# Two one-hot products of 32 rows side by side, and ScalarE's expert casts behind the third group's exp

## The chip, the cores and the metric

One Trainium2 chip, 8 cores. Every core runs the same program on its own batch element, a sequence of 128 rows of 256 features, with a copy of all weights read by each core for itself; the cores don't talk to each other. The metric is the device time of the slowest core in microseconds (us). A difference of 2% is about what a measurement of this kernel can tell from no change.

## The reference

A decoder layer: attention with block-scaled weights, a recurrence in place of cross-attention, and a mixture of experts.

```python
# attention, 16 heads of 128; weights are codes times one scale per block of 32 rows
w = codes * jnp.repeat(scales, 32, axis=0)          # q, k, v: (256, 2048); o: (2048, 256)
q, k, v = (xn @ w + b for ...)                       # xn = layernorm(x)
attn = softmax(q @ k.T / sqrt(128)); x = x + (attn @ v) @ wo + bo
# recurrence over time (wkv), keys = layernorm(x), values = ctx
x = x + wkv(time_decay, time_first, layernorm(x), ctx)
# experts: one shared and 7 routed, the best 3 of each row, gated
x = x + sum_e silu(xn @ W1[e]) * (xn @ Wg[e]) @ W2[e] * weight_e
```

## The kernel before

**Weights.** All weights come in 28 chunks of 512 KB ([128, 1024] f32), issued by SyncE in a fixed order into a ring of 14 tiles `w_st`. Chunks 0 to 15 (list `LOADS`) are the attention's: for each of four groups of four heads one chunk of Q, K, V and O; a pair such as (3, V) names group (counted from 0) and matrix. Chunks 16 to 27 are the experts' ("expert chunk" 0 to 11). The DMA into a ring tile waits until the tile's old chunk is used up (`block.sync`).

**Scales.** A chunk's scales are 8 rows of 512 numbers. TensorE spreads them over blocks of 32 partitions with two products per chunk (`spread_scales`, L696): a one-hot matrix `spread` [128, 128] against `sc` [128, 512] gives a PSUM bank for each half of the chunk. VectorE then multiplies codes by scales in place, one half after the other (`scale`, L483). `sc` holds the rounded (high) parts of 64 scale rows in the first 64 partitions and what rounding left (low parts) in the other 64, so one product over 128 rows adds both. The banks are mostly the same two (`bc_ps`), so a pair of products waits for the scaling before it.

**High and low parts.** V chunks and expert chunks are used in two parts: ScalarE casts the chunk to its high part (`high_part`, L355, tiles `w_s..h`), GpSimd subtracts to get the low part (`low_part`, L287, tiles `w_s..l`). Slots 0 to 3 of the names are the V chunks of the groups, slots 4 to 11 the expert chunks 0 to 7; expert chunks 8 to 11 use slots 0 to 3 again.

**Order.** Every engine runs a written-out order and waits on semaphores; an engine never passes a wait. A group on TensorE is: Q projection, pair for (g, V), K projection, pair for (g-1, O), transposes of the probabilities, output projection of group g-2, pair for (g+1, Q), scores, attention times V of group g-1, pair for (g+1, K), V projection. The softmax of a group goes VectorE `nmx` (L501), ScalarE exp (`softmax_exp`, L366), VectorE `rinv` and `probs` (L511, L517), and only then does VectorE take the next group's `queries` and `scale`. ScalarE's order in the attention is the loop that the diff changes. `HIGH_*` say how many expert chunks ScalarE has cast at four points (within the third group, before the last group's exp, before the keys, before the experts), and `LOW_*` how many GpSimd has subtracted (before the last V chunk, before the keys' layernorm, before the experts' layernorm). The inverse root of each layernorm (`rstd`, L282) runs on GpSimd between them.

Of the kernel before, what the change touches and what calls it, by code (L numbers as in the profile page):

```python
# [26 lines left out]
LOADS = [(0, Q), (0, K), (0, V), (1, Q), (1, K)]  # L27
# [12 lines left out]


UP_AT, DOWN_AT = (0, 1, 2, 3, 5, 6, 8, 9), (4, 7, 10, 11)
HIGH_G2, HIGH_G3, HIGH_KEYS, HIGH_X3 = 4, 7, 8, 12
LOW_V3, LOW_X2, LOW_Y = 4, 6, 7


HIGHS = (0, 1, 2, *(NG + l for l in range(HIGH_G2)), 3, *(NG + l for l in range(HIGH_G2, NFFN)))
# [6 lines left out]

WARM_START, WARM_X1, WARM_X2, WARM_KEYS = 8, 10, 9, 20
EPS = 1e-5
SPREAD_0 = 3 * SCALE_ROWS
SCALE = float(DH) ** -0.5

C_BQ, C_BK, C_BV, C_DECAY, C_FIRST, C_GATE = 0, NH, 2 * NH, 3 * NH, 3 * NH + KT, 3 * NH + 2 * KT  # L60
# [26 lines left out]
def decoder_layer(nc, x_in, ctx_in, weights, scales, consts, rows, out):  # L87
    with ExitStack() as stack:
        def sb(name, shape, dt=F32):
            return stack.enter_context(nc.sbuf_tensor(name, shape, dt))  # L90
# [13 lines left out]
        cst = sb("cst", [P, C_ALL])  # L104
        row = sb("row", [P, R_ALL])
        ident = sb("ident", [P, P])
        spread = sb("spread", [P, P // 2, BLK], F32R)
        sc_raw = [sb(f"sc_raw{i}", [P, HALF]) for i in range(2)]
        sc = [sb(f"sc{i}", [P, HALF], F32R) for i in range(2)]

# [36 lines left out]
        we = sb("we", [P, NE])  # L147
        th = [sb(f"th{i}", [P, D]) for i in range(2)]
        h = [sb(f"h{i}", [P, D]) for i in range(HS)]

        flat_hT = [spread[:, 16 + 8 * i:24 + 8 * i, :].rearrange("p a b -> p (a b)") for i in range(2 * HS)]
        hT = [[tiles(t) for t in flat_hT[2 * i:2 * i + 2]] for i in range(HS)]

        bc_ps = [bank(f"bc_ps{i}") for i in range(2)]
# [15 lines left out]
        w_ld = [sem(f"w_ld{i}") for i in range(STAGE)]  # L170
        stored = sem("stored")

        pool_cst, spread_first, spread_rest, sc_hi, sc_lo, sc_lo1, wexp_s, dec_s, u_s, pads, decay_p = (sem(n) for n in (
            "pool_cst", "spread_first", "spread_rest", "sc_hi", "sc_lo", "sc_lo1", "wexp_s", "dec_s", "u_s", "pads",
            "decay_p"))
# [102 lines left out]
        def _(pool):  # L278
# [10 lines left out]
            def low_parts(a, b):  # L289
                for l in range(a, b):  # L290
# [10 lines left out]
                               pattern=[[1, NE], [-1, NE]], channel_multiplier=0).then_inc(pool_cst, 1)  # L301
            rstd_of(0)


            pool.wait_ge(ln_x, 1)
            pool.tensor_tensor(spread[:, SPREAD_0:], spread_over(ident[:, SPREAD_0:P // 2], BLK),
                               spread_over(ident[:, P // 2 + SPREAD_0:], BLK), ALU.add).then_inc(spread_rest, 1)

            pool.memset(centre[:, 1], -1.0 / D)
            pool.tensor_scalar(centre[:, 0], ident[:], -1.0 / D, None, ALU.add).then_inc(centre_s, 1)  # L310
            for t in (past_e, past_ev, decay):
# [9 lines left out]
            low_part(0)  # L321
            pool.wait_ge(row_ld, 16)
            pool.tensor_tensor(x[:], x[:], row[:, R_BO:R_BO + D], ALU.add).then_inc(x_bo, 1)
            u = slice(P // 2, P)
            pool.wait_ge(sc_hi, 2)
            pool.wait_ge(x_bo, 1)
            pool.tensor_tensor(sc[1][u], sc_raw[1][u], sc[1][u].bitcast(F32), ALU.subtract).then_inc(sc_lo1, 1)
            pool.wait_ge(sc_lo1, 1)
            low_part(1)
            low_part(2)  # L330
            low_parts(0, LOW_V3)
# [15 lines left out]
        def _(act):  # L347
# [49 lines left out]
            for g in range(NG):  # L397
                if g:
                    high_part(g)
                    copy_pT(g - 1)  # L400
                if g == 2:
                    high_parts(0, HIGH_G2)
                if g == NG - 1:
                    high_parts(HIGH_G2, HIGH_G3)
                softmax_exp(g)
                copy_v(g)
            copy_pT(NG - 1)
            copy_pT(NG)
            high_parts(HIGH_G3, HIGH_KEYS)
# [7 lines left out]
            for ct in range(KT):  # L417
                a = act.activation(past_e[:, ct, 1:SEG], keys_ps[:, ct], ACT.Exp, bias=u_past[:, ct:ct + 1])
# [3 lines left out]
            for ct in range(KT):  # L422
                a = act.activation(own_e[:, ct, 1:S], keys_ps[:, ct, 1:S], ACT.Exp, bias=u_own[:, ct:ct + 1])
# [27 lines left out]
        def _(dve):  # L451
            sub, mult, add = ALU.subtract, ALU.mult, ALU.add
# [66 lines left out]
            def outputs(n):  # L519
# [6 lines left out]
                dve.tensor_tensor(oT[g % 2][:, some], o, bias, add).then_inc(o_done, 1)  # L526

            dve.wait_ge(pool_cst, 4)
            dve.tensor_tensor(spread[:, 0:SPREAD_0], spread_over(ident[:, 0:SPREAD_0], BLK),
                              spread_over(ident[:, P // 2:P // 2 + SPREAD_0], BLK), add).then_inc(spread_first, 1)  # L530
            dve.wait_ge(x_ld, 16)
            layernorm(0, x[:], lambda: None, low_scales)
            scale(0, Q)
# [125 lines left out]
        def _(pe):  # L659
# [21 lines left out]
                return mm  # L681

            def spread_scales(g, m):
                c, n = load_of(g, m), P // BLK
                if c > 2:
                    pe.wait_ge(spread_rest, 1)
                    if c >= TABLE:
                        pe.wait_ge(sc_lo1, 1)

                    banks = spread_banks(c)  # L690
                    last = max(b for b in range(c) if any(old is new for old in spread_banks(b) for new in banks))
                    scaled(pe, *LOADS[last])
                for k in range(2):
                    at = c % TABLE * SCALE_ROWS + k * n
                    lhs = spread[:, at:at + n, :].rearrange("p a b -> p (a b)")
                    pe.matmul(spread_banks(c)[k][:], lhs, sc[c // TABLE][:], start=True,  # L696
                              stop=True).then_inc(bc_psum, 1)

            def project_T(g, m, ps, ready, used):

# [238 lines left out]
```

## Time and profile before

| | |
|---|---|
| median of 3 runs (lowest to highest) | 98.38 us (97.47 to 100.15) |
| the profiled execution | 98.61 us |
| its slowest core, 2: first to last instruction | 96.5 us |
| the other cores | 90.6 to 95.6 us |
| TensorE busy | 84.4 us, 87% |
| VectorE, ScalarE, GpSimd busy | 57.8, 39.0, 48.0 us |
| the 26 recorded one-hot products, L696 | 10.3 us busy |
| DMA | 15.85 MB, mean 164 GB/s |

What a run's time has beyond the slowest core's span is 98.61 - 96.5 = 2.11 us. Busy times say how much work an engine has, not what sets the end: TensorE is nearly always busy but for one stretch in the middle, and what it waits for there has to be followed through the other engines' orders.

### The profile page before, as it was taken

The numbers are of one execution on the slowest core, as the hardware profiler recorded it, in microseconds if no ns is written. First come the engines' busy times: TensorE is split into PE (matmuls) and PEld (weight loads), VectorE is DVE, ScalarE is ACT, GpSimd is POOL, SyncE is SP. The second block draws the span as 40 slices with busy tenths as digits, with TensorE's granted clock in tenths as the row PEclk, the third lists the DMA queues.
The fourth block names the chain that finished last, engine by engine and source line by source line (L and its number), as shares of the span: only waits on it lengthen the run. The fifth ranks groups of instructions, "written<-read, shape, count | busy, mean of one in ns | idle before, by whom it ended". The sixth has DMA issues, their size and how long they took to land.

```text
span 96.5 us, 1465 instructions; the slowest of 8 cores (90.6 to 96.5 us)
## 1 busy us (share of the span) xinstructions
PE 84.4 (87%) x501; PEld 73.7 (76%) x501; DVE 57.8 (60%) x126; ACT 39.0 (40%) x91; POOL 48.0 (50%) x42
## 2 busy tenths in 40 slices
PE   2999969998899999993059998999999989999990
PEld 2989958897689989893048894986888867888980
DVE  3345298689795878700783077325983599556731
ACT  6200306254253240487446745602982342424320
POOL 4039505461900072099988990002960999991000
PEclk9999999999999999999955599999999999999999
DMA  1969995999999999999600089500000000000001
GB/s 20 243 156 323 266 287 108 230 347 343 359 322 316 348 306 341 372 333 350 245 17 0 3 248 409 212 7 0 0 0 0 0 0 0 0 7 0 0 0 54
DMA packets 5046, 15.85 MB, mean 164 GB/s; under 512 B 688, under 2 KB 1200, under 8 KB 5040
## 3 DMA queue, kind: packets, MB, share of 16 engines
q1 hardware_dynamic: 5040, 15.77, 51.3%
q8 instruction: 4, 0.07, 0.3%
q14 instruction: 2, 0.02, 0.1%
HBM read 15.64 MB, written 0.13 MB: 163 GB/s over the span
## 4 chain that ended last, share of the span: by engine, by line
PE 38%; DMA 27%; DVE 14%; issue 6%; POOL 6%; ACT 4%; SPq 2%; DVEq 0%; ACTq 0%; POOLq 0%
DMA w_st<-weights 27%; PE w_ps L752 6%; PE w_ps L673 6%; PE bc_ps L760 5%; DVE w_st L483 4%; PE q_ps L673 3%; PE bc_ps L673 3%; POOL w_s0l L287 2%; POOL w_s1l L287 2%; PE q_ps L709 2%; ACT s_ps L366 2%; PE bc_ps L696 1%; PE k_ps L673 1%; DVE qT L489 1%; PE t_ps L742 1%
## 5 line engine op out<-in xcount | busy, mean ns | idle before, releaser
L483 DVE TENSOR_TENSOR w_st<-w_st,bc_ps 128x512 f32<-128x512 f32 x26 | 16.6, 682 | 3.7 <-PE bc_ps L696 2.2
L696 PE MATMUL bc_ps<-sc,spread 128*128 128x512 f32 x26 | 10.3, 479 | 5.8 <-DVE w_st L483 5.8
L752 PE MATMUL w_ps<-w_st,oT 128*128 128x256 f32 x32 | 9.6, 443 | 0.0
L696 PEld LDWEIGHTS bc_ps<-sc,spread 128*128 128x128 f32 x26 | 4.4, 209 | 6.6 <-issue 6.6
L282 POOL TENSOR_TENSOR rstd<-veps,mhalf 128x1 f32<-128x1 f32 x3 | 1.7, 560 | 14.7 <-DVE veps L461 14.7
L709 PEld LDWEIGHTS k_ps<-xnf,w_st 128*128 128x128 f32 x64 | 7.7, 191 | 1.4 <-DVE w_st L483 1.2
L709 PE MATMUL k_ps<-xnf,w_st 128*128 128x128 f32 x64 | 7.9, 276 | 1.0 <-DVE w_st L483 1.0
L287 POOL TENSOR_TENSOR w_s2l<-w_st,w_s2h 128x1024 fp32r<-128x1024 f32 x2 | 4.8, 2379 | 7.8 <-ACT w_s2h L355 7.8
L709 PEld LDWEIGHTS q_ps<-xnf,w_st 128*128 128x128 f32 x64 | 7.8, 192 | 0.4
L709 PE MATMUL q_ps<-xnf,w_st 128*128 128x128 f32 x64 | 7.8, 275 | 0.0
L752 PEld LDWEIGHTS w_ps<-w_st,oT 128*128 128x128 f32 x32 | 6.8, 227 | 1.0
L366 ACT ACTIVATE s_ps<-s_ps,nmx 128x128 f32<-128x128 f32 x14 | 4.7, 339 | 7.0 <-DVE nmx L501 5.0
L760 PE MATMUL bc_ps<-sc,spread 128*128 128x512 f32 x29 | 7.2, 400 | 0.0
L287 POOL TENSOR_TENSOR w_s0l<-w_st,w_s0h 128x1024 fp32r<-128x1024 f32 x2 | 4.8, 2394 | 4.4 <-ACT w_s0h L355 4.4
L760 PEld LDWEIGHTS bc_ps<-sc,spread 128*128 128x128 f32 x29 | 5.4, 188 | 1.1
L287 POOL TENSOR_TENSOR w_s1l<-w_st,w_s1h 128x1024 fp32r<-128x1024 f32 x2 | 4.8, 2380 | 2.2 <-ACT w_s1h L355 2.2
L764 PE MATMUL bc_ps<-ident 128*128 128x128 f32 x16 | 3.8, 431 | 1.7 <-POOL ident L297 1.7
L287 POOL TENSOR_TENSOR w_s3l<-w_st,w_s3h 128x1024 fp32r<-128x1024 f32 x2 | 4.8, 2380 | 0.2 <-ACT w_s3h L355 0.2
L764 PEld LDWEIGHTS bc_ps<-ident 128*128 128x128 f32 x16 | 3.5, 331 | 1.7 <-POOL ident L297 1.7
L511 DVE RECIPROCAL rinv<-rsum 128x4 f32<-128x4 f32 (+1 forms) x5 | 0.8, 169 | 6.5 <-ACT s_ps L366 6.5
L726 PEld LDWEIGHTS s_ps<-kT,qT 128*128 128x128 f32 x28 | 4.2, 209 | 0.4
L287 POOL TENSOR_TENSOR w_s4l<-w_st,w_s4h 128x1024 fp32r<-128x1024 f32 x1 | 2.4, 2371 | 4.0 <-ACT w_s4h L355 4.0
(259 smaller groups left out, 205.0 us busy)
## 6 DMA issues: line engine op xcount, KB each, us to landing
w_st<-weights SPq DMA_DIRECT2D x28, 512.0 KB, 15.2
sc_raw<-scales SPq DMA_DIRECT2D x2, 256.0 KB, 6.7
row<-rows SPq DMA_DIRECT2D x1, 135.0 KB, 13.8
x<-x_in SPq DMA_DIRECT2D x1, 128.0 KB, 2.8
ctxT<-ctx_in SPq DMA_DIRECT2D x1, 128.0 KB, 18.4
out<-x SPq DMA_DIRECT2D x1, 128.0 KB, 1.7
cst<-consts SPq DMA_DIRECT2D x1, 33.0 KB, 7.0
```

Of the source, the lines that this page charges most:

```text
L282: pool.tensor_tensor(rstd[:], veps[:], mhalf[:], ALU.pow).then_inc(ln_rs, 1)
L287: pool.tensor_tensor(lo[:], whole(i)[:], hi[:].bitcast(F32), ALU.subtract).then_inc(w_lo, 1)
L366: a = act.activation(at, at, ACT.Exp, bias=nmx[:, i:i + 1], accum_out=rsum[:, i:i + 1])
L483: dve.tensor_tensor(half, half, spread_banks(c)[k][:], mult).then_inc(row_mul, 1)
L489: dve.scalar_tensor_tensor(qT[:], heads(q_ps[:]), SCALE, bias, mult, add).then_inc(q_done, 1)
L673: mm = pe.matmul(out_, l[a], r[b], start=start and n == i == 0, stop=stop and n == len(passes) - 1 and i == len(pairs) - 1)
L696: pe.matmul(spread_banks(c)[k][:], lhs, sc[c // TABLE][:], start=True, stop=True).then_inc(bc_psum, 1)
L709: mm = pe.matmul(ps[:, i * S:(i + 1) * S], w[:, at:at + DH], xnf[:, kt], start=kt == 0, stop=kt == KT - 1)
L726: mm = pe.matmul(scores_at(g, i), qT[:, i], kT[:, i], start=True, stop=True)
L752: mm = pe.matmul(w_ps[:, 0:D], oT[g % 2][:, i], w[:, at[i]:at[i] + D], start=False, stop=g == NG - 1 and i == GH - 1)
L760: pe.matmul(bc_ps[1][:], lhs, sc[0][:], start=True, stop=True)
L764: pe.matmul(bc_ps[1][:, 0:P], ident[:], ident[:], start=True, stop=True)
```

## The change

1. `spread_scales`: scale rows lie in four strips of 32 partitions, 16 high rows and 16 copies for the low parts each. The two products of a chunk read one strip each (strips 0 and 1 for even chunks, 2 and 3 for odd), with a `tile_position` of their own, 32 rows instead of 128. The host lays the scales out so.
2. `spread` shrinks from [128, 2048] to [128, 512]: VectorE builds it with two reductions and a copy, and GpSimd's part of it (L306, 1280 columns) goes. The experts' `hT` tiles, which lay in `spread`, get tiles of their own.
3. Low parts of scales: on VectorE one operation with a per-partition factor `low_row` (0 or -1) on all 128 partitions; on GpSimd for the second half of the chunks a multiplication and an addition on 128 partitions in place of one subtraction on 64.
4. ScalarE: the first expert casts move behind the third group's exp and copy of V, and the numbers `HIGH_*`, `LOW_*` change.

```diff
-HIGH_G2, HIGH_G3, HIGH_KEYS, HIGH_X3 = 4, 7, 8, 12
-LOW_V3, LOW_X2, LOW_Y = 4, 6, 7
+HIGH_G2, HIGH_G3, HIGH_KEYS, HIGH_X3 = 3, 5, 8, 11
+LOW_V3, LOW_X2, LOW_Y = 2, 5, 7
...
-            pool.wait_ge(ln_x, 1)
-            pool.tensor_tensor(spread[:, SPREAD_0:], spread_over(ident[:, SPREAD_0:P // 2], BLK),
-                               spread_over(ident[:, P // 2 + SPREAD_0:], BLK), ALU.add).then_inc(spread_rest, 1)
...
-            pool.tensor_tensor(sc[1][u], sc_raw[1][u], sc[1][u].bitcast(F32), ALU.subtract).then_inc(sc_lo1, 1)
-            pool.wait_ge(sc_lo1, 1)
+            pool.tensor_tensor(sc[1][:], sc[1][:].bitcast(F32), spread_over(low_row[:], HALF)[:, 0],
+                               ALU.mult).then_inc(sc_masked, 1)
+            pool.wait_ge(sc_masked, 1)
+            pool.tensor_tensor(sc[1][:], sc_raw[1][:], sc[1][:].bitcast(F32), ALU.add).then_inc(sc_lo, 1)
...
                     copy_pT(g - 1)
-                if g == 2:
-                    high_parts(0, HIGH_G2)
                 if g == NG - 1:
                     high_parts(HIGH_G2, HIGH_G3)
                 softmax_exp(g)
                 copy_v(g)
+                if g == 2:
+                    high_parts(0, HIGH_G2)
...
-                dve.tensor_tensor(sc[0][u], sc_raw[0][u], sc[0][u].bitcast(F32), sub).then_inc(sc_lo, 1)
+                dve.scalar_tensor_tensor(sc[0][:], sc[0][:].bitcast(F32), low_row[:], sc_raw[0][:], mult,
+                                         add).then_inc(sc_lo, 1)
...
-            dve.tensor_tensor(spread[:, 0:SPREAD_0], spread_over(ident[:, 0:SPREAD_0], BLK),
-                              spread_over(ident[:, P // 2:P // 2 + SPREAD_0], BLK), add).then_inc(spread_first, 1)
+            dve.tensor_reduce(once[:], ident.rearrange("p (i j) -> p j i", j=BLK // 2), AX.X, add).then_inc(once_s, 1)
+            strips = ident.rearrange("p (q i j) -> p q i j", i=2, j=BLK // 2)
+            dve.tensor_reduce(low_row[:], strips[:, :, 1], AX.XY, add, negate=True).then_inc(once_s, 1)
+            dve.wait_ge(once_s, 2)
+            dve.tensor_copy(spread.rearrange("p s (a b) -> p (s a) b", b=BLK), spread_over(once[:], BLK)).then_inc(
+                spread_s, 1)
...
                 for k in range(2):
-                    at = c % TABLE * SCALE_ROWS + k * n
-                    lhs = spread[:, at:at + n, :].rearrange("p a b -> p (a b)")
-                    pe.matmul(spread_banks(c)[k][:], lhs, sc[c // TABLE][:], start=True,
-                              stop=True).then_inc(bc_psum, 1)
+                    strip = slice((2 * (c % 2) + k) * BLK, (2 * (c % 2) + k + 1) * BLK)
+                    pe.matmul(spread_banks(c)[k][:], spread[strip, c % TABLE // 2], sc[c // TABLE][strip], start=True,
+                              stop=True, tile_position=(strip.start, 0)).then_inc(bc_psum, 1)
```

TensorE keeps its order. ScalarE, before, from the third group's V cast to the last group's casts (`w_s2h`, `w_s3h` are V chunks of the third and fourth group, `w_s4h` to `w_s10h` expert chunks 0 to 6):

```order
L355 CAST w_s2h<-w_st 128x1024
L379 COPY pT<-t_ps 128x512
L355 CAST w_s4h<-w_st 128x1024
L355 CAST w_s5h<-w_st 128x1024
L355 CAST w_s6h<-w_st 128x1024
L355 CAST w_s7h<-w_st 128x1024
L366 ACTIVATE s_ps,rsum<-s_ps,nmx 128x128 x4
L373 COPY v<-v_ps 128x512
L355 CAST w_s3h<-w_st 128x1024
L379 COPY pT<-t_ps 128x512
L355 CAST w_s8h<-w_st 128x1024
```

The same place now:

```order
L352 CAST w_s2h<-w_st 128x1024
L376 COPY pT<-t_ps 128x512
L363 ACTIVATE s_ps,rsum<-s_ps,nmx 128x128 x4
L370 COPY v<-v_ps 128x512
L352 CAST w_s4h<-w_st 128x1024
L352 CAST w_s5h<-w_st 128x1024
L352 CAST w_s6h<-w_st 128x1024
L352 CAST w_s3h<-w_st 128x1024
L376 COPY pT<-t_ps 128x512
L352 CAST w_s7h<-w_st 128x1024
L352 CAST w_s8h<-w_st 128x1024
```

The third group's exp (the row with x4) stood behind four expert casts and now stands ahead of three; the fourth cast, `w_s7h`, moved into the last group.

GpSimd, before, from expert chunk 0's low part to the experts' layernorm:

```order
L287 TENSOR_TENSOR w_s4l<-w_st,w_s4h 128x1024
L287 TENSOR_TENSOR w_s5l<-w_st,w_s5h 128x1024
L287 TENSOR_TENSOR w_s6l<-w_st,w_s6h 128x1024
L287 TENSOR_TENSOR w_s7l<-w_st,w_s7h 128x1024
L287 TENSOR_TENSOR w_s3l<-w_st,w_s3h 128x1024
L287 TENSOR_TENSOR w_s8l<-w_st,w_s8h 128x1024
L287 TENSOR_TENSOR w_s9l<-w_st,w_s9h 128x1024
L282 TENSOR_TENSOR rstd<-veps,mhalf 128x1
L338 TENSOR_TENSOR past_ev<-past_e,ctxT 128x2x128
L340 TENSOR_TENSOR own_ev<-own_e,ctxT 128x256
L287 TENSOR_TENSOR w_s10l<-w_st,w_s10h 128x1024
L282 TENSOR_TENSOR rstd<-veps,mhalf 128x1
```

The same place now:

```order
L289 TENSOR_TENSOR w_s4l<-w_st,w_s4h 128x1024
L289 TENSOR_TENSOR w_s5l<-w_st,w_s5h 128x1024
L289 TENSOR_TENSOR w_s3l<-w_st,w_s3h 128x1024
L289 TENSOR_TENSOR w_s6l<-w_st,w_s6h 128x1024
L289 TENSOR_TENSOR w_s7l<-w_st,w_s7h 128x1024
L289 TENSOR_TENSOR w_s8l<-w_st,w_s8h 128x1024
L284 TENSOR_TENSOR rstd<-veps,mhalf 128x1
L335 TENSOR_TENSOR past_ev<-past_e,ctxT 128x2x128
L337 TENSOR_TENSOR own_ev<-own_e,ctxT 128x256
L289 TENSOR_TENSOR w_s9l<-w_st,w_s9h 128x1024
L289 TENSOR_TENSOR w_s10l<-w_st,w_s10h 128x1024
L284 TENSOR_TENSOR rstd<-veps,mhalf 128x1
```

The last V chunk's low part (`w_s3l`) has two expert chunks ahead of it, not four; ahead of the first `rstd` there is one expert chunk less in all, and between the two `rstd` one more.

## Rows read from the trace of the kernel before

**Rows 1.** the page's part 2: granted TensorE clock in tenths, GB/s moved, 40 slices

```profile
PEclk9999999999999999999955599999999999999999
...
GB/s 20 243 156 323 266 287 108 230 347 343 359 322 316 348 306 341 372 333 350 245 17 0 3 248 409 212 7 0 0 0 0 0 0 0 0 7 0 0 0 54
```

**Rows 2.** span and mean granted clock of two cores

```profile
core 1: 90.6 us, clock 1.000
core 2: 96.5 us, clock 0.963
```

**Rows 3.** timeline of ScalarE, core 2: start us, length us, what, [idle before, releaser]

```profile
39.70 1.05 ACT L355 CAST w_s4h<-w_st 128x1024 fp32r<-128x1024 f32 x1 [4.54 <-DMA w_st<-weights]
...
42.34 1.05 ACT L355 CAST w_s6h<-w_st 128x1024 fp32r<-128x1024 f32 x1 [0.26 <-DMA w_st<-weights]
44.04 1.04 ACT L355 CAST w_s7h<-w_st 128x1024 fp32r<-128x1024 f32 x1 [0.66 <-DMA w_st<-weights]
44.99 0.34 ACT L366 ACTIVATE s_ps<-s_ps,nmx 128x128 f32<-128x128 f32 x1
...
46.38 0.59 ACT L373 COPY v<-v_ps 128x512 f32<-128x512 f32 x1
```

**Rows 4.** timeline of VectorE, core 2, 37 to 47 us

```profile
37.80 0.68 DVE L501 TENSOR_REDUCE nmx<-s_ps 128x4 f32<-128x512 f32 x1
...
46.52 0.18 DVE L511 RECIPROCAL rinv<-rsum 128x4 f32<-128x4 f32 x1 [6.10 <-ACT s_ps L366]
```

**Rows 5.** timeline of TensorE, core 2, 31 to 50 us

```profile
31.08 0.71 PE L696 MATMUL bc_ps<-sc,spread 128*128 128x512 f32 x2
...
33.39 0.71 PE L696 MATMUL bc_ps<-sc,spread 128*128 128x512 f32 x2
...
40.18 1.95 PE L709 MATMUL q_ps<-xnf,w_st 128*128 128x128 f32 x16
41.89 0.71 PE L696 MATMUL bc_ps<-sc,spread 128*128 128x512 f32 x2
...
49.37 1.19 PE L696 MATMUL bc_ps<-sc,spread 128*128 128x512 f32 x2 [4.99 <-DVE w_st L483]
```

**Rows 6.** busy time by stretch, core 2: engines, granted clock, DMA share, GB/s

```profile
50.00:60.00 10.00, 9.77 (x44) 7.93 (x42) 4.59 (x11) 5.98 (x15) 7.17 (x4) 0.74 0.42 146
```

**Rows 7.** timeline of TensorE, core 1, 42 to 53 us

```profile
42.46 0.71 PE L696 MATMUL bc_ps<-sc,spread 128*128 128x512 f32 x2
...
46.25 0.70 PE L696 MATMUL bc_ps<-sc,spread 128*128 128x512 f32 x2 [1.29 <-DVE w_st L483]
...
52.13 0.63 PE L673 MATMUL v_ps<-w_s3l,xnTh 128*128 128x512 f32 x2
```

**Rows 8.** timeline of GpSimd, core 2, 20 to 75 us

```profile
20.81 1.27 POOL L327 TENSOR_TENSOR sc<-sc_raw,sc 64x512 fp32r<-64x512 f32 x1
24.27 2.37 POOL L287 TENSOR_TENSOR w_s1l<-w_st,w_s1h 128x1024 fp32r<-128x1024 f32 x1 [2.18 <-ACT w_s1h L355]
...
65.26 0.58 POOL L282 TENSOR_TENSOR rstd<-veps,mhalf 128x1 f32<-128x1 f32 x1 [7.52 <-DVE veps L461]
...
69.14 2.42 POOL L287 TENSOR_TENSOR w_s10l<-w_st,w_s10h 128x1024 fp32r<-128x1024 f32 x1
74.91 0.55 POOL L282 TENSOR_TENSOR rstd<-veps,mhalf 128x1 f32<-128x1 f32 x1 [3.34 <-DVE veps L461]
```

**Rows 9.** single one-hot products, core 2: two matmuls, then a weight load

```profile
15.53 0.40 PE L696 MATMUL w_ps<-sc,spread 128*128 128x512 f32 x1
15.76 0.39 PE L696 MATMUL t_ps<-sc,spread 128*128 128x512 f32 x1
...
15.53 0.19 PEld L696 LDWEIGHTS t_ps<-sc,spread 128*128 128x128 f32 x1
```

**Rows 10.** timeline of VectorE, core 2, the first 9 us

```profile
4.09 0.43 DVE L456 BATCH_NORM_STATS2 st<-x 128x6 f32<-128x256 f32 x1 [1.46 <-DMA x<-x_in]
...
8.08 1.29 DVE L483 TENSOR_TENSOR w_st<-w_st,bc_ps 128x512 f32<-128x512 f32 x2 [1.32 <-DMA w_st<-weights]
```

More of the change, by code:

```diff
@@ L56 @@
 EPS = 1e-5
-SPREAD_0 = 3 * SCALE_ROWS
 SCALE = float(DH) ** -0.5
@@ L106, in decoder_layer @@
         ident = sb("ident", [P, P])
-        spread = sb("spread", [P, P // 2, BLK], F32R)
+        once = sb("once", [P, BLK // 2])
+        low_row = sb("low_row", [P, 1])
+        spread = sb("spread", [P, 4, P], F32R)
         sc_raw = [sb(f"sc_raw{i}", [P, HALF]) for i in range(2)]
@@ L149, in decoder_layer @@
         h = [sb(f"h{i}", [P, D]) for i in range(HS)]
-        flat_hT = [spread[:, 16 + 8 * i:24 + 8 * i, :].rearrange("p a b -> p (a b)") for i in range(2 * HS)]
+        flat_hT = [sb(f"hT{i}", [P, D], F32R) for i in range(2 * HS)]
         hT = [[tiles(t) for t in flat_hT[2 * i:2 * i + 2]] for i in range(HS)]
@@ L171, in decoder_layer @@
         stored = sem("stored")
-        pool_cst, spread_first, spread_rest, sc_hi, sc_lo, sc_lo1, wexp_s, dec_s, u_s, pads, decay_p = (sem(n) for n in (
-            "pool_cst", "spread_first", "spread_rest", "sc_hi", "sc_lo", "sc_lo1", "wexp_s", "dec_s", "u_s", "pads",
+        pool_cst, once_s, spread_s, sc_masked, sc_hi, sc_lo, wexp_s, dec_s, u_s, pads, decay_p = (sem(n) for n in (
+            "pool_cst", "once_s", "spread_s", "sc_masked", "sc_hi", "sc_lo", "wexp_s", "dec_s", "u_s", "pads",
             "decay_p"))
@@ L323, in _ @@
             pool.tensor_tensor(x[:], x[:], row[:, R_BO:R_BO + D], ALU.add).then_inc(x_bo, 1)
-            u = slice(P // 2, P)
             pool.wait_ge(sc_hi, 2)
-            pool.wait_ge(x_bo, 1)
-            pool.tensor_tensor(sc[1][u], sc_raw[1][u], sc[1][u].bitcast(F32), ALU.subtract).then_inc(sc_lo1, 1)
-            pool.wait_ge(sc_lo1, 1)
+            pool.tensor_tensor(sc[1][:], sc[1][:].bitcast(F32), spread_over(low_row[:], HALF)[:, 0],
+                               ALU.mult).then_inc(sc_masked, 1)
+            pool.wait_ge(sc_masked, 1)
+            pool.tensor_tensor(sc[1][:], sc_raw[1][:], sc[1][:].bitcast(F32), ALU.add).then_inc(sc_lo, 1)
             low_part(1)
@@ L471, in low_scales @@
             def low_scales():
-                u = slice(P // 2, P)
                 dve.wait_ge(sc_hi, 1)
-                dve.tensor_tensor(sc[0][u], sc_raw[0][u], sc[0][u].bitcast(F32), sub).then_inc(sc_lo, 1)
+                dve.scalar_tensor_tensor(sc[0][:], sc[0][:].bitcast(F32), low_row[:], sc_raw[0][:], mult,
+                                         add).then_inc(sc_lo, 1)
             def scale(g, m):
@@ L683, in spread_scales @@
             def spread_scales(g, m):
-                c, n = load_of(g, m), P // BLK
+                c = load_of(g, m)
                 if c > 2:
-                    pe.wait_ge(spread_rest, 1)
                     if c >= TABLE:
-                        pe.wait_ge(sc_lo1, 1)
+                        pe.wait_ge(sc_lo, 2)
                     banks = spread_banks(c)
@@ L757, in keep_warm @@
             def keep_warm(n):
-                lhs = spread[:, 0:P // BLK, :].rearrange("p a b -> p (a b)")
                 for _ in range(n):
-                    pe.matmul(bc_ps[1][:], lhs, sc[0][:], start=True, stop=True)
+                    pe.matmul(bc_ps[1][:], spread[:, 0], sc[0][:], start=True, stop=True)
             pe.wait_ge(pool_cst, 4)
@@ L764, in _ @@
                 pe.matmul(bc_ps[1][:, 0:P], ident[:], ident[:], start=True, stop=True)
-            pe.wait_ge(spread_first, 1)
+            pe.wait_ge(spread_s, 1)
             pe.wait_ge(sc_lo, 1)
@@ L915 @@
         NG, SCALE_ROWS, HALF))
-    scales = np.stack([rows_of[m][g] for g, m in LOADS]).reshape(2, P // 2, HALF)
+    scales = np.stack([rows_of[m][g] for g, m in LOADS]).reshape(2, 4, 4, BLK // 8, HALF)
+    scales = scales.transpose(0, 2, 1, 3, 4).reshape(2, 4, 1, BLK // 2, HALF)
+    scales = np.broadcast_to(scales, (2, 4, 2, BLK // 2, HALF)).reshape(2, P, HALF)
     cols = [a[f"L0_attn_b{c}"].reshape(NH, DH).T for c in "qkv"]
@@ L922 @@
         "weights": np.concatenate([att, ffn]),
-        "scales": np.concatenate([scales, scales], 1),
+        "scales": scales,
         "consts": np.concatenate(cols, 1),
```

## The prediction

> **What bounds the kernel now.** I read the page's 40 slices first: the granted clock is full but for three slices at 5 tenths in the middle (48 to 55 us), and just there the DMA stops and starts again [rows 1]. So something stalls all engines at 44 to 50 us. Then the cores: core 1 is through in 90.6 us with the clock at 1.000, core 2 in 96.5 us with 0.963 [rows 2]. Then the timelines of core 2 around the hole, from the engine that stands idle back to what it waits for. TensorE has no work between its K projection and the pair (2, O): 4.99 us of idle time, ended by VectorE's scaling of (3, V) [rows 5]. VectorE had nothing to do for 6.10 us before `rinv`, waiting for ScalarE's exp; the maximum that the exp needs was there at 37.80 + 0.68 = 38.48 [rows 4]. ScalarE began the exp only at 44.99: ahead of it in its order stand four casts of expert chunks that had yet to land, the first after 4.54 us of waiting, the last at 44.04 [rows 3]. So a cast for the experts, the program's last stage, holds the softmax, that holds VectorE's queue, that holds TensorE. When TensorE comes back, the stretch from 50 to 60 us runs at a mean granted clock of 0.74 (a mixture of the levels 1.2 and 2.4 GHz) [rows 6]. The stall is paid twice, as idle time and as clock.
>
> **ScalarE's order.** With the exp ahead of the casts, what is TensorE's next limit? From the pair (2, V) to the pair (1, O), one group earlier and without a stall, it takes 33.39 - 31.08 = 2.31 us [rows 5]. The pair (3, V) began at 41.89, so the pair (2, O) can begin at 44.20 in place of 49.37, if VectorE keeps up: 5.17 us. VectorE does: exp from 38.5, 1.39 us long (44.99 to 46.38 [rows 3]), leaves it the `probs` at 39.9, before TensorE ends the Q projection at 41.89, so its queue is as it was one group earlier. The rest of the program, from the pair (2, O) to the end, took 96.5 - 49.37 = 47.13 us on core 2, and 90.6 - 46.25 = 44.35 us on core 1, whose clock did not fall [rows 2, 5, 7]. I take that 2.78 us as the clock's share. Core 2: 44.20 + 44.35 = 88.55 us, 7.95 us less.
>
> But the metric is the slowest core. Core 1 waited 1.29 us only [rows 7]: its chunks landed earlier. It has 42.46 + 2.31 + 44.35 = 89.12 us ahead of it, more than core 2. So core 1, which begins its pair (3, V) 0.57 us later than core 2, becomes the slowest: 89.12 + 2.11 (what a run has beyond its span) = 91.23 us, 7.38 us below the profiled 98.61. The median of the runs shown is 0.23 us under the profiled execution; I leave that in the range.
>
> **What the moved casts now stand ahead of.** ScalarE: copy of V at 40.2 to 40.9 (TensorE starts its next projection at 40.18 [rows 5], the copy is 0.59 long [rows 3]), three casts 0.95 apart (44.04 to 44.99 [rows 3]) until 43.8; their chunks have landed by then (the third at 42.34 at the latest [rows 3]). The last V cast wants the scaled chunk at about 44, so it doesn't wait for them. Two more casts stand ahead of the last group's exp, from about 46 to 48; that exp wants to begin at about 48. By then all 24 chunks issued have landed, since the DMA falls silent at 48 us [rows 1]. Cost nothing, spare small. Three casts (before: one) ahead of the keys' exps, 1.9 us more, lie while TensorE ends the output projection and VectorE starts the layernorm, and GpSimd's 7.52 us of waiting for that layernorm's `rstd` [rows 8] shows how slack this place is; the cast behind the first tanh, 1.05 us, delays a tanh whose reader, the second expert's gating, stands behind the whole gate.
>
> GpSimd: its first expert low part begins at 40.9 + 1.05 = 41.95. Two of them and the last V chunk's, at up to 2.42 us each [rows 8], end at 49.2. TensorE wants that V low part 52.13 - 46.25 = 5.88 us behind the pair (2, O) [rows 7], at 50.1: spare 0.9. Three more end at 56.4, and `rstd`, wanted at 65.26 - 7.95 = 57.3 [rows 8], has 0.9 spare. Between the two `rstd` now stand two low parts: 69.14 + 2 x 2.42 = 73.98 against 74.91 [rows 8], spare 0.9. Nothing, then, but three places with less than 1 us each where 7.52 and 3.34 us stood for the two `rstd` [rows 8]. SyncE: chunks 24 on were released late by the stalled TensorE (the second burst at 55 to 62 us [rows 1]) and now go out some 7 us earlier, to nobody's harm.
>
> **Preparation.** VectorE's three instructions (128, 128 and 512 columns) cost at most 0.68 us each, what a reduction of 512 columns takes [rows 4], 2.04 in all. VectorE idles 1.46 us before x's first use and 1.32 us, waiting for a chunk, before the first scaling [rows 10]: even if the old build gave none of its time back, 0.58 us would pass the first cover, and the second takes it. If the second cover were gone, that 0.58 would be the cost. GpSimd loses the 1280-column build, which nothing waited for, and its low scales take two instructions for one: 1.27 us more at 22.1, where it idles 2.18 us before `w_s1l` [rows 8]. Cost of all this: nothing.
>
> **The packed pair.** Alone, a product takes 0.40 us, but the next begins 0.23 us later [rows 9]: 0.17 us is a tail that the next one covers. Side by side, one of the two 0.23 us goes: the gain is at most 0.23 a pair. The trace before shows no change between 128-row and 32-row products, so its price is bounded: nothing at one end (+0.23); at the other the tail of 0.17 lies bare on entering and on leaving and a weight load of 0.19 [rows 9] as well: 0.23 - 0.34 - 0.19 = -0.30. I take one bare tail, +0.06, since the entry must wait for full-height work still in the array, while behind a pair TensorE often has a load to do anyway.
>
> The Trainium skill (TensorE: Matmul & The Clock Gate, section Part 3: Packing small matmuls) says that matmuls in different row groups run at once, starting some 4 ns apart; by that alone the gain is the whole 0.23 and the sum 89.6.
>
> Where does a pair count? The group's loop alternates: behind the pairs (2, V) and (3, V) TensorE's K projection and VectorE's queries and scaling run neck and neck (the pair (1, O) follows right on that scaling), so a shorter pair there turns into a wait. Group 0's pairs and those of group 1 up to (0, O) lie under waits for chunks or for VectorE. That leaves seven: (2, Q), (2, K), (1, O), (3, Q), (3, K), (2, O), (3, O). 7 x 0.06 = 0.42 us. Ends: 7 x 0.23 = 1.6 gained; if a pair gets longer it counts at about ten places, 10 x 0.30 = 3.0 lost.
>
> **Sum:** 98.61 - 7.38 - 0.42 = 90.81, say **90.8 us**.
>
> **Rivals.**
> First, the packed pair is dearer than the one before. For it: a switch in and one out at each of 16 chunks, in a stream where everything else is full height. Against it: half of the streaming is gone. Both tails bare give 0.23 - 0.34 = -0.11, at ten places 1.1: 92.3 us; with the bare load 94.2.
> The Trainium skill (TensorEngine Tiling (Array Packing), section Tiling Modes, Key Properties) says that changing the tiling mode drains the TensorE; by it this rival would be the forecast, 92.3. No row of the kernel before has such a change.
>
> Second, a new wait takes the place of part of the old. For it: the three spares of 0.9 us on GpSimd and the exp of the last group behind two casts. If one low part (2.42) too many falls ahead of `rstd` or the last V projection, the end moves by 2.42 - 0.9 = 1.5: 92.3 us; with two such 93.8. Against it: in core 1, almost without stall, GpSimd had the same work in the same time and still waited for `rstd`.
>
> Third, the move doesn't do what it says: the casts now stall the last group's exp as they did the third's, and only the clock is won: 98.6 - 2.8 = 95.8. Against it: all chunks are down at 48 us.
>
> Fourth, slower: the granted clock falls in the attention, where the 32-row products stand. Core 2 lost 2.78 us for a mean clock of 0.963 over 96.5 us, which is 0.037 x 96.5 / 0.5 = 7.1 us at the lower level, 0.39 us for each. To end 2% above 98.6 it takes 9.8 us, so 25 us at the lower level, two thirds of the attention; all 38 us of it give 91.2 + 15 = 106. For it: nothing but that such products don't occur before. Against it: they are 0.3 us in every 2, and the rest of the stream is as dense as ever; before, the clock fell only after 5 us of idle time.
>
> **Chances.** Forecast 0.62 (alone 89.4 to 91.8), dear pair 0.18, new wait 0.12, move without effect 0.04, slower 0.02, better than 89.4 0.02. The range must reach over the first two rivals but for their far ends: low 89.4 (all of the packing's gain, a run 0.2 under the profiled one), high 93.6. Faster by over 2% means under 96.4: 0.96. Within 2% 0.02, slower 0.02. 2% is about what a measurement of this kernel tells from no change.
>
> **What will show it.** Right: no wait of VectorE for the third group's exp; the pair (2, O) on core 2 within 0.3 us of 44.2; the clock at full in all slices; the slowest core one that was fast before, and all spans within some 2 us of 89; GpSimd short of waits for `rstd`. Pairs: TensorE's spacing from the Q projection's end to the K projection's start, 0.60 us now (2.31 less the projection's 1.71 [rows 5]), should be about 0.06 shorter; if longer, the first rival. If low parts end the waits of TensorE or of `rstd`, the second. The forecast would be wrong if chunks landed later than in the run before, since ScalarE's last V cast now stands behind three of them.

## The result and the profile after

The changed kernel takes 91.66 us (median of 4 runs, 91.51 to 91.93) where the kernel before took 98.45 (97.47 to 100.15). The ratio is 0.934, 95% interval 0.927 to 0.942. The forecast was 90.8 us, range 89.4 to 93.6. In some executions of every kernel, the kernel before among them, a core or a whole die ran some per cent slower than the rest: every ratio leaves these executions out, and so does every time below that is not called a median.

The profiled execution took 91.93 us; its slowest core is core 1 with 90.2 us. The hole in the middle is gone. Two of the page's lines in 40 slices, to be held against [rows 1]:

```profile
PEclk9999999999999999999999999999999999999999
...
GB/s 20 225 164 307 290 318 136 173 295 329 366 334 346 298 351 307 334 343 351 318 334 84 49 296 403 194 0 0 0 0 0 0 0 0 0 7 0 0 0 58
```

The clock is full in every slice. The DMA still pauses once, at 47 to 52 us, and its second burst now comes right behind.

Spans and clocks of two cores, the slowest among them, against [rows 2]:

```profile
core 1: 90.2 us, clock 1.000
core 2: 89.1 us, clock 0.996
```

All eight lie between 87.3 and 90.2 us; before it was 90.6 to 96.5. Core 2 went from 96.5 to 89.1, core 1 from 90.6 to 90.2. That is the prediction's point about the metric: the slowest core gains less than the core that had stalled longest. That it is core 1 which comes last is chance: in the other three executions it was core 0, 2 and 6.

ScalarE on core 1, which answers to [rows 3]:

```profile
39.91 0.34 ACT L363 ACTIVATE s_ps<-s_ps,nmx 128x128 f32<-128x128 f32 x1 [3.56 <-DVE nmx L498]
...
42.40 1.05 ACT L352 CAST w_s4h<-w_st 128x1024 fp32r<-128x1024 f32 x1
...
44.29 1.05 ACT L352 CAST w_s6h<-w_st 128x1024 fp32r<-128x1024 f32 x1
45.62 1.05 ACT L352 CAST w_s3h<-w_st 128x1024 fp32r<-128x1024 f32 x1 [0.28 <-DVE w_st L480]
...
48.55 1.05 ACT L352 CAST w_s8h<-w_st 128x1024 fp32r<-128x1024 f32 x1
50.53 0.34 ACT L363 ACTIVATE s_ps<-s_ps,nmx 128x128 f32<-128x128 f32 x1 [0.93 <-DVE nmx L503]
```

The third group's exp begins at 39.91, straight after its maximum, the copy of V follows, then the three expert casts 0.95 apart with no wait for a chunk. The last V cast (45.62) waits 0.28 us for VectorE, not for a cast ahead of it. The last group's exp (50.53) waits for its own maximum, not for the two casts put ahead of it.

VectorE on core 1, against the 6.10 us of [rows 4]:

```profile
41.70 0.17 DVE L508 RECIPROCAL rinv<-rsum 128x4 f32<-128x4 f32 x1
...
43.70 0.69 DVE L486 SCALAR_TENSOR_TENSOR qT<-q_ps,bq 128x512 f32<-128x512 f32 x1 [1.11 <-PE q_ps L709]
```

No wait before `rinv`; the next wait is for TensorE's Q projection. So TensorE is the bound here, as forecast. But TensorE's own rows, against [rows 5] and [rows 7], have a surprise (the first is the Q projection one group earlier):

```profile
30.36 1.95 PE L709 MATMUL q_ps<-xnf,w_st 128*128 128x128 f32 x16
...
41.72 1.95 PE L709 MATMUL q_ps<-xnf,w_st 128*128 128x128 f32 x16
43.59 0.50 PE L696 MATMUL bc_ps<-sc,spread 32*128 32x512 f32 x2
44.02 2.05 PE L709 MATMUL k_ps<-xnf,w_st 128*128 128x128 f32 x16
46.00 0.50 PE L696 MATMUL bc_ps<-sc,spread 32*128 32x512 f32 x2
...
52.01 0.62 PE L674 MATMUL v_ps<-w_s3l,xnTh 128*128 128x512 f32 x2
```

From the start of the pair (3, V) to the start of the pair (2, O) it takes 46.00 - 43.59 = 2.41 us. The same piece, unstalled, took 2.31 with full-height pairs. And the Q projection ahead of the pair takes 43.59 - 41.72 = 1.87 us until the pair may begin, where it took 41.89 - 40.18 = 1.71. The pair's own time, to the start of what follows, is 0.43 us. The weight loads of the same place:

```profile
43.59 0.18 PEld L696 LDWEIGHTS bc_ps<-sc,spread 32*128 32x128 f32 x2
44.02 1.86 PEld L709 LDWEIGHTS k_ps<-xnf,w_st 128*128 128x128 f32 x16 [0.24 <-issue]
```

Core 2 has the same 2.4 us (44.72 - 42.30) between the two pairs:

```profile
42.30 0.50 PE L696 MATMUL bc_ps<-sc,spread 32*128 32x512 f32 x2
...
44.72 0.49 PE L696 MATMUL bc_ps<-sc,spread 32*128 32x512 f32 x2
```

The K projection's first weight load on core 1 begins only with its first matmul at 44.02, after 0.24 us in which the loader stood idle though nothing held it ("issue"). With full-height pairs (core 2 of the kernel with the order alone, below) the same load begins 0.22 us ahead of its matmul, at 41.66 against 41.88.

GpSimd on core 1, against [rows 8]:

```profile
48.19 2.36 POOL L289 TENSOR_TENSOR w_s3l<-w_st,w_s3h 128x1024 fp32r<-128x1024 f32 x1
...
59.01 0.57 POOL L284 TENSOR_TENSOR rstd<-veps,mhalf 128x1 f32<-128x1 f32 x1 [1.47 <-DVE veps L458]
...
68.64 0.55 POOL L284 TENSOR_TENSOR rstd<-veps,mhalf 128x1 f32<-128x1 f32 x1 [1.01 <-DVE veps L458]
```

The last V chunk's low part ends at 50.55, and TensorE takes it at 52.01: 1.46 us of spare. The two `rstd` find GpSimd idle for 1.47 and 1.01 us.

VectorE's new preparation, against [rows 10]:

```profile
1.67 0.37 DVE L526 TENSOR_REDUCE once<-ident 128x16 f32<-128x128 f32 x1 [1.67 <-POOL ident L299]
...
2.20 0.43 DVE L530 CAST spread<-once 128x512 fp32r<-128x512 f32 x1
4.15 0.43 DVE L453 BATCH_NORM_STATS2 st<-x 128x6 f32<-128x256 f32 x1 [1.52 <-DMA x<-x_in]
```

It takes 0.96 us in all, as long as the old one, and ends 1.52 us before x is there.

### The profile page after: what moved, and what is told of

Its sections match the earlier page's. It is cut to its first block, busy times and chain, and to the rows that moved or that the text cites. A ratio compares the mean times of both kernels' runs of the same rounds, so it can differ in the third digit from the quotient of the medians.

```text
span 90.2 us, 1460 instructions; the slowest of 8 cores (87.3 to 90.2 us)
## 1 busy us (share of the span) xinstructions
PE 81.1 (90%) x501; PEld 67.7 (75%) x501; DVE 57.7 (64%) x128; ACT 38.8 (43%) x91; POOL 46.6 (52%) x42
## 4 chain that ended last, share of the span: by engine, by line
PE 56%; DMA 16%; DVE 13%; SPq 8%; issue 3%; POOL 1%; ACT 0%; DVEq 0%; ACTq 0%
DMA w_st<-weights 16%; PE w_ps L752 7%; PE w_ps L674 6%; PE bc_ps L759 5%; SPq L265 5%; PE k_ps L709 4%; PE q_ps L709 4%; PE bc_ps L696 4%; PE v_ps L674 4%; PE t_ps L742 3%; PE q_ps L674 3%; DVE w_st L480 3%; PE bc_ps L674 3%; PE s_ps L726 3%; PE k_ps L674 2%
## 5 line engine op out<-in xcount | busy, mean ns | idle before, releaser
L752 PE MATMUL w_ps<-w_st,oT 128*128 128x256 f32 x32 | 7.9, 379 | 0.0
L696 PE MATMUL bc_ps<-sc,spread 32*128 32x512 f32 x26 | 6.5, 493 | 1.3 <-DVE w_st L480 1.1
L759 PE MATMUL bc_ps<-sc,spread 128*128 128x512 f32 x29 | 7.2, 400 | 0.0
L759 PEld LDWEIGHTS bc_ps<-sc,spread 128*128 128x128 f32 x29 | 5.4, 188 | 1.1
L752 PEld LDWEIGHTS w_ps<-w_st,oT 128*128 128x128 f32 x32 | 5.7, 190 | 0.6
L696 PEld LDWEIGHTS bc_ps<-sc,spread 32*128 32x128 f32 x26 | 2.4, 181 | 3.3 <-DVE w_st L480 1.6
L486 DVE SCALAR_TENSOR_TENSOR qT<-q_ps,bq 128x512 f32<-128x512 f32 x4 | 2.7, 686 | 2.2 <-PE q_ps L709 2.2
L726 PEld LDWEIGHTS s_ps<-kT,qT 128*128 128x128 f32 x28 | 3.6, 191 | 0.6 <-issue 0.5
```

The source lines that it names most:

```text
L696: pe.matmul(spread_banks(c)[k][:], spread[strip, c % TABLE // 2], sc[c // TABLE][strip], start=True, stop=True, tile_position=(strip.start ...
L726: mm = pe.matmul(scores_at(g, i), qT[:, i], kT[:, i], start=True, stop=True)
L752: mm = pe.matmul(w_ps[:, 0:D], oT[g % 2][:, i], w[:, at[i]:at[i] + D], start=False, stop=g == NG - 1 and i == GH - 1)
L759: pe.matmul(bc_ps[1][:], spread[:, 0], sc[0][:], start=True, stop=True)
```

## Experiments

Every kernel ran on all 8 cores, in turns with the kernel before on the same chip. The kernel before took 97.4 us on the chip that ran the order alone, the changed kernel again, the packing alone and the packed pairs twice, and 97.3 on the chip of the others.

**The order alone, and the changed kernel again.** Full-height pairs and the old preparation, with only this:

```diff
 # the kernel before, with
+HIGH_G2, HIGH_G3, HIGH_KEYS, HIGH_X3 = 3, 5, 8, 11
+LOW_V3, LOW_X2, LOW_Y = 2, 5, 7
...
-                if g == 2:
-                    high_parts(0, HIGH_G2)
                 if g == NG - 1:
                     high_parts(HIGH_G2, HIGH_G3)
                 softmax_exp(g)
                 copy_v(g)
+                if g == 2:
+                    high_parts(0, HIGH_G2)
```

> The kernel before with part 4 of the change alone: the casts behind the third group's exp and the new counts, full-height pairs and the old preparation. Theory A (a packed pair costs both bare tails, about 0.1 us more than the old one, at some ten places; the order brings the whole gain): 90.6 us, 1 us under the changed kernel's 91.66, and 2.31 us from the start of pair (3, V) to the start of pair (2, O) where the changed kernel has 2.41. Theory B (the pair gains 0.06 as predicted): 92.1 us. In both the clock is full in all slices.

> The changed kernel once more, on the same chip as the run with the order alone, so that the two can be set side by side: 91.7 us in both theories.

Measured, as medians: the order alone 90.24 us, ratio to before 0.926 (0.920 to 0.933); the changed kernel on the same chip 91.52 us, ratio 0.938 (0.933 to 0.942). Taking packing and preparation out of the change makes it 1.28 us faster. TensorE with the order alone:

```profile
28.81 1.95 PE L709 MATMUL q_ps<-xnf,w_st 128*128 128x128 f32 x16
...
39.63 1.95 PE L709 MATMUL q_ps<-xnf,w_st 128*128 128x128 f32 x16
41.34 0.71 PE L696 MATMUL bc_ps<-sc,spread 128*128 128x512 f32 x2
41.88 1.95 PE L709 MATMUL k_ps<-xnf,w_st 128*128 128x128 f32 x16
43.65 0.70 PE L696 MATMUL bc_ps<-sc,spread 128*128 128x512 f32 x2
```

Again with the Q projection one group earlier first: 1.71 us from the Q projection to the pair, 0.54 to the K projection, 2.31 from pair to pair. Its slowest core has 88.1 us:

```profile
core 2: 88.1 us, clock 0.997
```

Theory A's times come out, the piece from pair to pair is shorter by 0.10 us as it says, and theory B falls. This is also the version that beats both kernels. But the pairs don't make up the whole 1.28 us. The profiled executions of the two kernels, all eight cores of each, give this by stretch:

| | order alone | changed kernel again |
|---|---|---|
| first to third Q projection, cores that wait for no chunk | 17.77 to 17.80 us | 17.89 to 17.92 us |
| third to fourth Q projection, all cores | 10.79 to 10.84 | 11.36 to 11.38 |
| fourth Q projection to the end, median core | 48.37 | 48.47 |
| span | 86.2 to 88.1 | 87.3 to 89.6 |

That is 0.1 + 0.55 + 0.1 us, some 0.8 us, and most of it in the one group in which four pairs follow each other without a stall. The rest comes from the first 12 us. Ahead of the layernorm's transposes TensorE runs 20 products on `ident` (L769). In the changed kernel's execution they took 2.50 to 2.53 us on cores 0, 4, 5 and 7 and 4.13 to 4.63 on cores 1, 2, 3 and 6:

```profile
6.32 2.53 PE L769 MATMUL w_ps<-ident 128*128 128x128 f32 x20
```

```profile
6.58 4.58 PE L769 MATMUL w_ps<-ident 128*128 128x128 f32 x20
```

(cores 0 and 1). Cores 1, 2, 3 and 6 have spans of 89.2 to 89.6 us, the other four 87.3 to 88.0. With the order alone no core took more than 2.94 us there, though in two of its five unprofiled executions one core had a span of 89.2 and 89.8 us, some 2 above most of the rest. Over all profiled executions of this document 21 of 48 cores with packed pairs took over 3.8 us, and one of 32 with full-height pairs: core 1 of the kernel before, the one that the prediction takes for its slowest. The granted clock reads 1.00 there on both kinds of core. Whether the packed pair ahead of these products brings the slow start, the new preparation, or the moment at which they start, no run tells apart.

**The packing alone.** The changed kernel with ScalarE's old order and the old counts.

```diff
 # the changed kernel, with
+HIGH_G2, HIGH_G3, HIGH_KEYS, HIGH_X3 = 4, 7, 8, 12
+LOW_V3, LOW_X2, LOW_Y = 4, 6, 7
...
+                if g == 2:
+                    high_parts(0, HIGH_G2)
                 if g == NG - 1:
                     high_parts(HIGH_G2, HIGH_G3)
                 softmax_exp(g)
                 copy_v(g)
-                if g == 2:
-                    high_parts(0, HIGH_G2)
```

> The changed kernel with the old order of ScalarE and the old counts: packing and preparation alone. Theory A: the stall of some 5 us on the slow cores comes back and swallows what the pairs ahead of it lose, since the exp waits for chunks and not for TensorE; only (2, O) and (3, O) count: 98.7 us, within 0.5 of the kernel before. Theory B: 98.3 us. A rival to both, that the new preparation or the strips' layout brings a part of the gain, would show as under 97.5 us.

Measured: 97.3 us, ratio 0.996 (0.990 to 1.002), no difference from the kernel before. Its slowest core's TensorE, and the clock by slices:

```profile
42.59 0.50 PE L696 MATMUL bc_ps<-sc,spread 32*128 32x512 f32 x2
43.03 2.05 PE L709 MATMUL k_ps<-xnf,w_st 128*128 128x128 f32 x16
48.65 0.79 PE L696 MATMUL bc_ps<-sc,spread 32*128 32x512 f32 x2 [3.57 <-DVE w_st L480]
```

```profile
PEclk9999999999999999999955599999999999999999
```

The stall and the low clock are back. The theories' figures, 98.7 and 98.3, are too close to each other for this run to part them; the measured time is under both, and under the 97.5 us that was to speak for a gain by the preparation, since all three were reckoned from a kernel before at 98.4 and this chip ran it in 97.4. What the ratio shows is that packing and preparation bring nothing of the gain.

**Each packed pair twice, and each full-height pair twice.** The first on the changed kernel, the second on the one with the order alone; the same edit to the loop over a chunk's halves:

```diff
-                for k in range(2):
+                for r, k in ((0, 0), (0, 1), (1, 0), (1, 1)):
...
+                    if r:
+                        mm.then_inc(bc_psum, 1)
```

> The changed kernel with each packed pair issued twice, the second time over the same banks, without a change of height between; the result is the same. If the two products of a pair run side by side, a repetition costs 0.23 us, at some ten places 2.3: 94.0 us, and TensorE's next projection starts 0.66 us behind the pair in place of 0.43. If they run one behind the other, so that a pair is dear for that reason and not for the change of height, a repetition costs 0.46: 96.3 us and 0.89 us.

> The kernel with the order alone (90.2 us) with each full-height pair issued twice, as the control to the packed pairs issued twice, where a repetition took 0.23 us of TensorE's time. Two full-height products can't run side by side: 0.46 us a repetition, at ten places 4.6: 94.8 us, and 1.0 us from a pair's start to the next start in place of 0.55. If a place counts less because TensorE waits for VectorE there, it is under that.

Packed: 93.99 and 94.08 us (ratio 0.964, 0.958 to 0.970). TensorE:

```profile
43.20 1.95 PE L711 MATMUL q_ps<-xnf,w_st 128*128 128x128 f32 x16
45.07 0.73 PE L696 MATMUL bc_ps<-sc,spread 32*128 32x512 f32 x4
45.73 2.05 PE L711 MATMUL k_ps<-xnf,w_st 128*128 128x128 f32 x16
```

Full height: 95.67 to 96.15 us (ratio 0.991, 0.983 to 0.999), over the 94.8 expected. Six more executions took 97.2 to 97.8 us, with one or two cores some 2 us behind the rest at full clock; that may be the slow start seen above, but no trace shows it. TensorE:

```profile
44.19 1.95 PE L710 MATMUL q_ps<-xnf,w_st 128*128 128x128 f32 x16
45.89 1.17 PE L696 MATMUL bc_ps<-sc,spread 128*128 128x512 f32 x4
46.89 1.95 PE L710 MATMUL k_ps<-xnf,w_st 128*128 128x128 f32 x16
```

From a packed pair's start to the K projection it is 45.73 - 45.07 = 0.66 us, 0.23 more than with one issue; at full height 46.89 - 45.89 = 1.00, 0.46 more. So the two products of a packed pair do run side by side: streaming costs half. The 1.87 us from the Q projection's start to the pair is there with one packed issue as with two (45.07 - 43.20), and 1.70 at full height (45.89 - 44.19). What is dear is the change of height, once per visit and not per product. In whole time a packed repetition costs about 94.0 - 91.5 = 2.5 us, a full-height one 95.9 - 90.2 = 5.7, which is 11 and 12 repetitions on the path: for a pair that gets clearly longer the "ten places" were one or two short.

**Strips of 64 rows.** The one-hot tile holds eight chunks, and each product takes one half of the array:

```diff
-                    strip = slice((2 * (c % 2) + k) * BLK, (2 * (c % 2) + k + 1) * BLK)
-                    pe.matmul(spread_banks(c)[k][:], spread[strip, c % TABLE // 2], sc[c // TABLE][strip], start=True,
+                    strip = slice(2 * k * BLK, 2 * (k + 1) * BLK)
+                    pe.matmul(spread_banks(c)[k][:], spread[strip, c % TABLE], sc[c // TABLE][strip], start=True,
```

> The changed kernel with strips of 64 rows in place of 32: each of a chunk's two products uses one half of the array; the scales are laid out so, the one-hot tile is twice as wide, and three of the experts' tiles lie in it again. If the price is that TensorE leaves the full height and comes back, it is as dear as with 32 rows: 91.5 us, 0.43 us from a pair's start to the next and 1.87 from the Q projection's start to the pair's. If it goes by the strip's height (more rows to load or to drain), these two numbers grow or shrink.

Measured: ratio 0.944 (0.934 to 0.953), 91.58 to 91.99 us. TensorE:

```profile
41.37 1.95 PE L710 MATMUL q_ps<-xnf,w_st 128*128 128x128 f32 x16
43.25 0.49 PE L697 MATMUL bc_ps<-sc,spread 64*128 64x512 f32 x2
43.67 2.05 PE L710 MATMUL k_ps<-xnf,w_st 128*128 128x128 f32 x16
45.66 0.50 PE L697 MATMUL bc_ps<-sc,spread 64*128 64x512 f32 x2
```

1.88 us, 0.42 us, and 2.41 from pair to pair: the same as with 32 rows. The strip's height doesn't matter, leaving the full height does.

**The old counts behind the moved exp.** The changed kernel with `HIGH_*` = 4, 7, 8, 12 and `LOW_*` = 4, 6, 7, nothing else.

> The changed kernel with the casts behind the third group's exp as there, but with the old counts (4, 7, 8, 12 for ScalarE; 4, 6, 7 for GpSimd). It tests the prediction's second rival: are GpSimd's spares really under 1 us? Two low parts more, 2.35 us each, then stand ahead of the last V chunk's, which ends at 50.6 on the changed kernel's slowest core and is wanted at 51.9: spare 1.3. If so, TensorE waits 4.7 - 1.3 = 3.4 us there: 95.0 us, and somewhat more if the clock falls. If the counts are idle, 91.6 us.

Measured: 96.16 us (95.70 to 96.59), ratio 0.989 (0.980 to 0.998). GpSimd of its slowest core, TensorE's wait for it, and the clock:

```profile
51.63 2.36 POOL L289 TENSOR_TENSOR w_s3l<-w_st,w_s3h 128x1024 fp32r<-128x1024 f32 x1
```

```profile
50.31 0.62 PE L674 MATMUL v_ps<-w_s3h,xnTl 128*128 128x512 f32 x2
54.04 1.22 PE L674 MATMUL v_ps<-w_s3l,xnTh 128*128 128x512 f32 x2 [3.10 <-POOL w_s3l L289]
```

```profile
PEclk9999999999999999999999755899999999999998
```

Two expert low parts more ahead of `w_s3l` make TensorE wait 3.10 us, and the clock falls behind it (7, 5, 5 and 8 tenths); the V projection's last two matmuls now take 1.22 us where they took 0.62 on the changed kernel. The new counts are no ornament: without them the moved exp keeps only about 1.1 of some 6 us (ratio 0.989 against 0.938). The prediction's second rival was a real mechanism that the counts keep away.

**The stall, kept warm.** The kernel before with products whose result nobody reads, in the place of the stall:

```diff
+WARM_STALL = 22
...
                 project_T(g, K, k_ps, k_psum, k_done)
+                if g == NG - 1:
+                    pe.wait_ge(o_done, NG - 2)
+                    lhs = spread[:, 0:P // BLK, :].rearrange("p a b -> p (a b)")
+                    for _ in range(WARM_STALL):
+                        pe.matmul(t_ps[:], lhs, sc[0][:], start=True, stop=True)
```

> The kernel before, stall and all, with 22 full-height products whose result is thrown away (into a bank that is free) between TensorE's last K projection and the pair (2, O), 4.9 us of them at full clock. It splits the stall's price. If 2.8 us of it is the clock that falls in the idle time, the clock stays full and the slow cores lose 2.8 us: about 95.5 us. If the tail was longer for another reason (late chunks), nothing is gained: 98 us or more. Cores with a short stall get up to 3.5 us longer in both, to 92 to 95.

Measured: 95.55 to 96.55 us, three of the four 95.55 to 95.72; ratio 0.986 (0.975 to 0.996). TensorE of the slowest core, and that core's clock:

```profile
43.69 5.25 PE L788 MATMUL t_ps<-sc,spread 128*128 128x512 f32 x22
49.17 0.70 PE L697 MATMUL bc_ps<-sc,spread 128*128 128x512 f32 x2 [0.23 <-DVE w_st L484]
```

```profile
core 3: 93.5 us, clock 1.000
```

The pair (2, O) still begins at 49.17, so the stall is as long as before; from there to the end it is 93.5 - 49.17 = 44.33 us, where core 2 of the kernel before took 47.13 and core 1, whose clock hadn't fallen, 44.35. The 2.8 us were the clock. The whole time falls by less, about 1.5 us, since cores whose stall was short now run the 22 products as well.

## Why the prediction was right in its result and wrong in one term

**Right: what stalled, and what it cost.** The casts ahead of the exp held ScalarE, and through VectorE TensorE. With the order alone the wait is gone (90.24 us), with the packing alone it is back. Its price in two parts, idle time and clock, was measured apart by the kept-warm stall: 44.33 us of tail against the 44.35 that the prediction took from core 1.

**Right, in part by luck: the whole gains less than core 2.** The prediction had 7.95 us for core 2 and only 7.38 for the whole, since core 1 would then come last. In the profiled execution core 2 gained 7.4 and core 1, with 90.2 us, is the last. Its tail from the pair (2, O) is 90.2 - 46.00 = 44.2 us, forecast 44.35. But core 1 was late in the kernel before because of its slow start (its 20 products took 3.87 us), and is last now for another reason: its first Q projection began at 9.70 us, 2.44 earlier than before, and from there to the third it took 20.66 us where 17.80 had been, with waits for chunks.

**Wrong: the packed pair.** The failed step is "I take one bare tail, +0.06": seven places, 0.42 us gained. Measured, per visit: 0.54 to 0.43 us from the pair's start to the next instruction's, a gain of 0.11; 0.16 us lost on entering (1.71 to 1.87 us behind a Q projection); and the rest of 2.41 against 2.31, which is another 0.05, lost in what follows. In sum -0.10. From one group's Q projection to the next, with four pairs, it was 39.63 - 28.81 = 10.82 us with the order alone and 41.72 - 30.36 = 11.36 on the changed kernel, -0.135 a pair. My own value for both tails bare was -0.11, and it was the first rival's. That it made 1.1 us at ten places and 1.28 were measured between the two kernels is in part coincidence: by the table above the pairs cost about 0.8, and the slow start on four cores goes with the rest. The row on which the choice rested, two products 0.23 us apart and 0.40 us long [rows 9], held the answer; what was wrong was the reason for sparing one of the two tails, that TensorE "often has a load to do anyway". The loader stands idle for 0.24 us behind a pair: at full height the next load starts 0.22 us ahead of its matmul, behind a packed pair it doesn't.

The Trainium skill (TensorEngine Tiling (Array Packing), section Tiling Modes, Key Properties) says that changing the tiling mode, not just the tile, drains the TensorE. The trace agrees: the 0.16 us on entering and the idle loader appear with one change per visit, whether the pair is issued once or twice and whether the strips have 32 or 64 rows. The other rule that the prediction weighed (TensorE: Matmul & The Clock Gate, section Part 3: Packing small matmuls), that matmuls in different row groups run at once, holds too: a repeated pair costs 0.23 us, not 0.46. The rival that rests on the drain had a chance of 0.18.

With -0.11 at ten places the sum would have been 91.23 + 1.1 = 92.3, the first rival's time. The profiled execution, 91.93 us, is 1.12 above the forecast of 90.81. In the sum's own terms, on core 1: 0.42 of gain by packing that did not come; the pair (3, V) at 43.59, 1.13 later than in the kernel before; 0.10 more from it to the pair (2, O); 0.15 less in the tail; and 0.38 less beyond the slowest core's span (91.93 - 90.2 = 1.73 us in place of 2.11). Of the 1.13, the dearer pairs make 0.54 + 0.17 = 0.71, and the start the rest, 2.86 - 2.44 = 0.42. So that the forecast lay within 0.9 us of the median is partly errors of opposite sign. "The pair (2, O) on core 2 within 0.3 us of 44.2" failed by the dearer pairs too: it began at 44.72, its pair (3, V) 0.41 us later than before and the piece behind it 0.11 longer than the forecast 2.31.

**Wrong, without harm: when the clock falls.** Against the fourth rival the prediction says that the clock fell only after 5 us of idle time. In the same trace core 5 waited 2.04 us, and its granted clock was 0.57 from 46 to 48 us:

```profile
core 5: 91.2 us, clock 0.978
```

```profile
45.24 0.70 PE L696 MATMUL bc_ps<-sc,spread 128*128 128x512 f32 x2 [2.04 <-DVE w_st L483]
```

**Spares.** Forecast 0.9 us at three places on GpSimd, measured 1.46, 1.47 and 1.01 on core 1: larger probably because TensorE itself was later. With the old counts the first of them turns into 3.10 us of waiting, so it was right to fear it.

**Which pairs count.** The claim that a shorter pair behind a Q projection turns into a wait for VectorE could not be tested, since no pair got shorter. A clearly longer one counts at 11 and 12 places by the doubled pairs. The 0.1 us of the packed pair doesn't add up that way: ahead of the third Q projection, where four products stand in one visit, it cost 0.1 us in all.

## What to carry to other kernels

Ask of every in-order engine what stands ahead of the instruction that the critical path needs, above all work for a far later stage that waits for a transfer: moving four casts behind an exp, with the counts that go with it, was worth about 7.2 us here (ratio 0.926), and on the core with the longest span 2.8 us of the old price came only from TensorE's clock, which fell at the wait. Products of few rows side by side save streaming but pay for each change between full height and strips; for one pair at a time between full-height matmuls the change costs more (0.1 us net) than the half of the streaming it saves. And when a change has two parts, run each alone: the faster part hid the slower one. Then set the cores of the two kernels side by side stretch by stretch, before the whole difference is put down to the part that was taken out: here it was some 0.8 of 1.28 us.

## What the runs showed of the hardware that was not expected

A change from 128-row matmuls to strips and back took about 0.33 us of TensorE's time beyond the streaming of the pair, the same for strips of 32 and of 64 rows (0.10 net loss + 0.23 saved). The granted clock fell at waits of 4.99 us (core 2 of the kernel before), 3.10 (with the old counts), 2.04 (core 5 of the kernel before, 0.57 from 46 to 48 us) and 1.65 (core 4 with the packing alone, 0.70 from 46 to 48 us), but not at 1.29 (core 1 of the kernel before). The same 20 start-up products took 2.50 us on some cores and up to 4.64 on others of one execution, at a granted clock that reads 1.00 on both; the cause is open.
